# A four-stream decoder kernel: how the causal half of the linear attention's odd heads is made, how per-token scale rows are made, and the order of steps on the engines

### What does this kernel compute?

```python
def _L1_attn_ref(x, Wqkv, bqkv, Wout, bout, proj):
    ...
    q_prime = jax.nn.relu(jnp.einsum('bhtd,hdm->bhtm', qf, pf))
    k_prime = jax.nn.relu(jnp.einsum('bhtd,hdm->bhtm', kf, pf))
    k_cumsum = jnp.cumsum(k_prime, axis=2)
    kv_prod = jnp.einsum('bhtm,bhtd->bhtmd', k_prime, vf)
    kv_cumsum = jnp.cumsum(kv_prod, axis=2)
    context = jnp.einsum('bhtm,bhtmd->bhtd', q_prime, kv_cumsum)
    norm = jnp.einsum('bhtm,bhtm->bht', q_prime, k_cumsum)
    out = context / (norm[..., None] + 1e-06)
...
    def act_quant(x):
        scale = 127.0 / jnp.clip(jnp.max(jnp.abs(x), axis=-1, keepdims=True), 1e-05)
        return jnp.clip(jnp.round(x * scale), -128, 127) / scale
```

### What does the change do?

Four things. (1) The bar matmul of the odd heads' scores is gone: the scores are written alone, ScalarE applies Relu as before, and GpSimd then zeroes what lies above the diagonal in place in SBUF with `affine_select` (128x512, f32), 4 times for each half of the heads, 32 times in all. TensorE's denominators wait for this in place of ScalarE. (2) The two scale rows of each batch are made by transposes of the broadcast column, not by matmuls against the identity. (3) `KEEP` goes from 235 extra matmuls in 82 places to 26 in 24 places. (4) The turns of all five engines are new.

```diff
 TURNS = {
     "tensor":
-        "a8 b1 a4 b1 a6 b2 a2 b1 a13 b3 a1 b4 p1 a2 b1 a3 b2 a4 b1 a2 b1 a1 b1 a6 b1 a2 b1 a4 b1 a4 b2 a3 b1 a2 b2 a2 "
...
+        "a11 b1 a7 b2 a2 b1 a13 b3 a1 b2 p1 a2 b2 a2 b2 a11 b1 a1 b2 a8 b1 a5 b2 a2 b1 a2 b1 a2 b1 a1 b1 a1 b1 a1 b4 a1 "
...
     "gpsimd":
-        "a7 b3 a5 b4 a4 b2 a1 b2 a1 b1 a5 b1 a2 b3 a2 b2 a2 b1 a1 b4 a1 b1 a2 b1 a4 b2 a2 b3 a1 b4 a4 w1 b1 a1 b4 a5 "
-        "b1 a2 b12 a2 b2",
+        "a7 b2 a1 b1 a2 b1 a2 b2 a2 b1 a10 b2 a1 b3 a1 b2 a1 b2 a1 b1 a4 b1 a1 b6 a2 b1 a1 b1 a1 b4 a1 b1 a1 b1 a3 b1 a3 "
+        "b1 a2 b1 a4 b2 a1 b2 a1 b2 a1 b1 a5 b2 a2 b2 w1 b3 a1 b2 a5 b2 a1 b15 a1 b1 a1 b1",
...
 KEEP = {
-    "self.turn3 0 0": 1, "cross.q1 0 0": 3, "cross.turn3 0 0": 2, "sign.xT1 0 0": 1,
...
-    "perf.state.1 1 1": 1, "perf.score1.1 1 1": 1, "mlstm.gate 1 1": 1, "mlstm.out0 1 1": 1, "mlstm.out2 1 1": 5,
-    "mlstm.before3 1 1": 1, "mlstm.out3 1 1": 7, "quant.turn0 1 1": 4, "quant.row1 1 1": 4, "quant.topT 1 1": 5,
-    "quant.row2 1 1": 7, "quant.down0 1 1": 10
+    "quant.turn1 0 0": 1, "quant.topT 0 0": 1, "sign.xT0 0 1": 1, "perf.xT1 0 1": 1, "perf.spread.1 0 1": 1,
+    "mlstm.out3 0 1": 1, "quant.turn0 0 1": 1, "self.score1 1 0": 2, "perf.qk.0 1 0": 1, "perf.ft.1 1 0": 1,
+    "perf.score1.1 1 0": 1, "quant.down0 1 0": 1, "perf.xT1 1 1": 1, "perf.score3.0 1 1": 1, "perf.ft.1 1 1": 1,
+    "perf.state.1 1 1": 1, "mlstm.gate 1 1": 1, "mlstm.out0 1 1": 1, "quant.turn0 1 1": 1, "quant.turn1 1 1": 1,
+    "quant.hidden0 1 1": 1, "quant.taps0 1 0": 1, "quant.topT 1 1": 2, "quant.row2 1 1": 1
 }
...
+        s.masked = signal("odd_scores_masked", NC * PAIRS)
...
                     two = [s.banks["perf", n, c, "masked", 2 * j + i] for i in range(2)]
                     claim(s, n, f"perf.score{j}.{c}", two[1])
-                    for u in reversed(two):
+                    for u in two:
                         pe.wait_ge(*u.free)
-                        if u is two[1]:
-                            nc.tensor.matmul(u.bank[:, :], identb[:, :], bar_upper[:, :, :].rearrange("p a b -> p (a b)"),
-                                             start=True, stop=False, skip_group_check=True)
                     for t in range(NT):
                         here = slice(t * P, (t + 1) * P)
                         for i, u in enumerate(two):
                             rows, pair = slice(PM * i, PM * i + PM), taken[2 * j + i] // 2
-                            ins = nc.tensor.matmul(u.bank[:, here], s.kf[rows, pair, here], s.qf[rows, pair, here], start=(i == 0), stop=True,
+                            ins = nc.tensor.matmul(u.bank[:, here], s.kf[rows, pair, here], s.qf[rows, pair, here], start=True, stop=True,
                                                    tile_position=(PM * i, 0), skip_group_check=True)
...
                     for r in range(4 * g, 4 * g + 4):
-                        pe.wait_ge(*s.banks["perf", n, c, "masked", r].read)
+                        if r % 2 == 0:
+                            pe.wait_ge(*s.banks["perf", n, c, "masked", r].read)
+                        else:
+                            pe.wait_ge(*s.masked.at(n, c * PAIRS + r // 2))
...
                 for t in range(NT):
-                    ins = nc.tensor.matmul(u.bank[:, t * P:(t + 1) * P], column[:, t:t + 1].broadcast_to([P, P]), ident[:, :],
-                                           start=True, stop=True)
+                    ins = nc.tensor.transpose(u.bank[:, t * P:(t + 1) * P], column[:, t:t + 1].broadcast_to([P, P]), ident[:, :])
                 ins.then_inc(u.filled, 1)
...
+                for j in range(PAIRS):
+                    yield f"perf.mask{j}.{c}"
+                    r = 2 * j + 1
+                    pool.wait_ge(*s.banks["perf", n, c, "masked", r].read)
+                    scores = s.inner[:, r % 4, :].rearrange("p (t q) -> p t q", t=NT)
+                    nc.gpsimd.affine_select(out=scores, in_=scores, pattern=[[0, NT], [1, P]], compare_op=ALU.is_ge, fill=0.0, base=0,
+                                            channel_multiplier=-1).then_inc(s.masked.sem, 1)
```

More of the change, by code:

```diff
@@ L37 @@
     "tensor":
[8 rows of a table removed]
-    "vector":
[11 rows of a table removed]
-    "scalar":
[8 rows of a table removed]
[7 rows of a table added]
+    "vector":
[10 rows of a table added]
+    "scalar":
[7 rows of a table added]
     "gpsimd":
-        "a7 b3 a5 b4 a4 b2 a1 b2 a1 b1 a5 b1 a2 b3 a2 b2 a2 b1 a1 b4 a1 b1 a2 b1 a4 b2 a2 b3 a1 b4 a4 w1 b1 a1 b4 a5 "
-        "b1 a2 b12 a2 b2",
+        "a7 b2 a1 b1 a2 b1 a2 b2 a2 b1 a10 b2 a1 b3 a1 b2 a1 b2 a1 b1 a4 b1 a1 b6 a2 b1 a1 b1 a1 b4 a1 b1 a1 b1 a3 b1 a3 "
+        "b1 a2 b1 a4 b2 a1 b2 a1 b2 a1 b1 a5 b2 a2 b2 w1 b3 a1 b2 a5 b2 a1 b15 a1 b1 a1 b1",
     "sync":
-        "w2 a2 w4 b1 a1 w1 a1 b3 w1 a2 b1 a4 b2 a1 b4 a2 b2",
+        "w2 a1 b1 a1 w1 a1 w3 b3 a1 w2 b1 a5 b1 a2 b6 a2 b1",
 }
 KEEP = {
[19 rows of a table removed]
[5 rows of a table added]
 }
```

### What did one profiled run look like?

The page is one execution under the profiler, slowest core; times in us unless marked ns, Lnnn a source line. Parts: engine busy times, 40 slices in busy tenths (PEclk is TensorE's granted clock), DMA queues, the critical chain, the costliest instruction groups (busy, mean ns, idle before and its releaser), DMA issues.

```text
span 848.1 us, 15194 instructions
## 1 busy us (share of the span) xinstructions
PE 787.7 (93%) x6103; PEld 529.7 (62%) x6171; DVE 573.0 (68%) x1470; ACT 355.4 (42%) x641; POOL 150.0 (18%) x231
## 2 busy tenths in 40 slices
PE   9999999999999889999989999999999979988485
PEld 6766556755676756578754666677556756657233
DVE  2458634762476779968889945466356675788786
ACT  3854213342263237573338433244352233483162
POOL 5011102100015210031420020100026120014200
PEclk9999999999999999999999999999999999999698
DMA  9700000010010000111000030000000000000000
GB/s 354 277 2 1 1 1 0 2 26 2 1 51 26 27 2 2 34 67 51 26 1 1 2 98 1 3 1 2 1 1 1 2 2 2 1 1 2 0 25 26
DMA packets 12742, 23.80 MB, mean 28 GB/s; under 512 B 768, under 2 KB 7040, under 8 KB 12416
## 3 DMA queue, kind: packets, MB, share of 16 engines
q1 hardware_dynamic: 12672, 22.82, 7.8%
HBM read 20.72 MB, written 2.10 MB: 27 GB/s over the span
## 4 chain that ended last, share of the span: by engine, by line
PE 75%; DVE 15%; issue 4%; ACT 3%; POOL 2%; DMA 1%; SPq 0%; DVEq 0%; ACTq 0%; POOLq 0%
PE bank L758 13%; PE bank L568 6%; PE bank L576 5%; PE bank L602 5%; PE bank L623 4%; PE bank L856 4%; PE bank L1097 3%; PE bank L1059 3%; PE bank L554 3%; PE bank L768 3%; PE bank L744 2%; PE bank L837 2%; PE bank L803 2%; PE bank L706 2%; PE bank L561 2%
## 5 line engine op out<-in xcount | busy, mean ns | idle before, releaser
L2084 POOL TENSOR_TENSOR rstd<-rstd,minus_half 128x2 f32<-128x2 f32 x56 | 42.7, 763 | 472.5 <-DVE rstd L1195 472.4
L758 PE MATMUL bank<-work,f0w 128*128 128x512 f16 x512 | 115.5, 379 | 0.1
L758 PEld LDWEIGHTS bank<-work,f0w 128*128 128x128 f16 x512 | 49.3, 98 | 58.8 <-issue 1.6
L1405 DVE SCALAR_TENSOR_TENSOR work<-bank,work 128x512 f16<-128x512 f32 x64 | 42.7, 685 | 48.4 <-ACT work L1907 48.3
L1907 ACT ACTIVATE work<-bank 128x512 f16<-128x512 f32 x64 | 37.0, 597 | 67.1 <-PE bank L758 51.0
L554 PE MATMUL bank<-bar_upper,identb 128*128 128x512 bf16 x201 | 57.7, 398 | 6.9 <-ACT work L1932 2.7
L623 PE MATMUL bank<-work 128*128 128x256 f32 x208 | 50.0, 381 | 0.4 <-DVE work L1302 0.4
L1945 ACT ACTIVATE work<-bank 128x512 f32<-128x512 f32 x32 | 19.1, 596 | 60.9 <-PE bank L856 60.9
L1270 DVE TENSOR_REDUCE small<-bank 128x1 f32<-128x512 f32 (+3 forms) x32 | 18.7, 586 | 35.2 <-PE bank L604 32.2
L623 PEld LDWEIGHTS bank<-work 128*128 128x128 f32 x208 | 38.0, 190 | 7.0 <-issue 1.7
L554 PEld LDWEIGHTS bank<-bar_upper,identb 128*128 128x128 bf16 x235 | 22.3, 103 | 32.0 <-issue 9.2
(11 more groups left out here) (303 smaller groups left out, 1776.1 us busy)
## 6 DMA issues: line engine op xcount, KB each, us to landing
work<-in_mask SPq DMA_DIRECT2D x4, 1024.0 KB, 10.3
xT<-in_xT SPq DMA_DIRECT2D x4, 512.0 KB, 4.8
ctxT<-in_ctxT SPq DMA_DIRECT2D x4, 512.0 KB, 4.8
perf_w<-in_k SPq DMA_DIRECT2D x3, 512.0 KB, 10.1
perf_w<-in_perf_w SPq DMA_DIRECT2D x1, 1536.0 KB, 6.4
x<-in_x SPq DMA_DIRECT2D x2, 512.0 KB, 14.1
ctx<-in_w SPq DMA_DIRECT2D x2, 512.0 KB, 12.2
work<-in_w SPq DMA_DIRECT2D x1, 1024.0 KB, 11.9
```

The costliest lines, as they stand in the source:

```text
L758: ins = nc.tensor.matmul(u.bank[:, :], f0w1[:, k, m * P:(m + 1) * P], s.h1[part][:, k, :], start=(k == 0 and part == 0), stop=(k == NF - 1 ...
L1405: low_part(what, m, dst, number + m, lambda o, x, hi: nc.vector.scalar_tensor_tensor(out=o, in0=x, scalar=0.0, in1=hi, op0=ALU.max, op1=AL ...
L2084: nc.gpsimd.tensor_tensor(s.rstd[:, two], s.rstd[:, two], minus_half[:, 0:2], ALU.pow).then_inc(s.rstd_made.sem, 1)
```

### What were the times without the change?

| what | value |
|---|---|
| time, median of 3 runs | 850.7 us (850.16 to 853.18) |
| span of the profiled execution | 848.1 us |
| TensorE (PE) busy | 787.7 us, 93% |
| TensorE weight loads (PEld) busy | 529.7 us, 62% |
| VectorE (DVE) busy | 573.0 us, 68% |
| ScalarE (ACT) busy | 355.4 us, 42% |
| GpSimd (POOL) busy | 150.0 us, 18% |

### Did it help?

About level: a run takes 0.28% less time than it did.

The kernel after took 849.22 us (median of 20 runs, 847.55 to 850.75), the kernel before 851.62 us (20 runs on the same chips, 848.79 to 854.53). The ratio is 0.9972, 95% interval 0.9961 to 0.9983: 2.4 us, 0.3%. The forecast was 838 us.

The account below looks back on a forecast made before the run. TensorE was taken to bound the kernel (busy 93% of the span, 75% of the chain). At most 33 us come off (fillers 22, bars about 7, rows 4); two thirds return, leaving 12: 838 us, range 819 to 858.

Parts of the forecast that it names:

- Fillers on the path are worth 22 us of gain: TensorE: unused matmuls are 3% of the chain of waits, 25 us; cutting 209 of 235 takes 22 us off.
- Two thirds of the 33 us are given back: Linear attention, memory and tail: more half-speed time, plus VectorE waits, take back two thirds of 33 us, leaving 12.
- strongest way to the other side: TensorE-bound work: lower clock for some 60 us adds 30 us or more, about 858 us; slower by over 0.5%: 0.20.
- Bars and rows: 11 us at most: TensorE: removing 32 bar matmuls takes about 7 us off the path, making scale rows by transposes 4 us.
- GpSimd's selects are mostly hidden: Between ScalarE and denominators: 32 selects of at least 0.63 us, about 20 us, mostly hidden by the other stream's work.

### Why was the prediction wrong?

The direction was right, the size was not. The prediction was 838 us, 13 us faster; the kernel after was 2.4 us faster (849.22 against 851.62 us). Of the 11 us between forecast and result, 8.5 us were won back by keeping TensorE's clock up in two stretches of 18 us.

**The main cause.** The change cuts the unused matmuls from 235 to 26. These fillers kept TensorE busy through its pauses in the linear attention, and with them the granted clock stayed at full speed there, 2.4 GHz. With only them cut from the kernel before, the mean clock fell from 0.980 to 0.934 and the kernel became slower, 858.9 against 851.7 us. With 22 of them put back, in the two stretches of linear attention where the clock had dropped to its lower level (1.2 GHz) for over 15 us each, the clock there was 1.00 again and the time 848.3 us. The same 22 put into the kernel after gave 840.7 us in place of 849.2. One group of 24 matmuls took 5.31 us without them and 2.84 us with them. So 8.5 us of the missing gain lie in two stretches of 18 us each, where the clock was 0.53 in the kernel after.

The Trainium skill, in "TensorE: Matmul & The Clock Gate", section "Part 1: The HAM clock gate", says that the clock has the two levels 1.2 and 2.4 GHz and depends on how busy TensorE has lately been. The traces agree: eight matmuls of one shape took 1.14 us before the fall and 2.09 us behind two pauses. In its section "Terms" the page puts the penalty at about the time spent at the low level times one minus the clock ratio. As an estimate from that rule, the 34 us (2 x 0.47 x 36) that the kernel after spent at the low level in the two stretches would cost 17 us. Measured, filling the pauses there gave 8.5 us between the medians and 10.5 us between the two profiled executions. The measurement decides; TensorE was busy for 28.3 of these 36 us, and the rule counts its pauses as well.

**Step by step.**

- *Fillers on the path are worth 22 us of gain.* The prediction took their share of the chain of waits, 3% or 25 us, as what their removal gives, and then let other causes take a part back. This is the step that failed. Cutting them alone gave -7 us, not +22, a difference of 29 us. The clock in the two stretches is 10.6 us of it (858.9 to 848.3). Even with the clock kept up there, the fillers still cut were worth 3.2 us (851.5 to 848.3), where their share of the chain says 20. These are 17 us short, and what took them is open: more time at the lower level elsewhere (the mean clock was still 0.951 against 0.980) and waits that had been hidden in the fillers' time were not separated. A filler's share of the chain says what it costs, and nothing of the speed that it buys for the work behind it.
- *Two thirds of the 33 us are given back.* The prediction took at most 33 us off the path, 22 for the fillers and 11 for bars and rows, and let the lower clock and new waits take two thirds of it back. The cause was named rightly, more time at half speed in linear attention, memory and tail, but under-sized: all but 2.4 us of the 33 was given back. The prediction's strongest way to the other side was 60 us more at the lower level and 858 us; the clock did that, with 71 us more (105 less 34), and the time did not follow. The new order of steps, which the prediction gave no term of its own, is 6.1 us of the difference (855.3 to 849.2 with 26 fillers).
- *Bars and rows: 11 us at most.* With select and transposes alone, at the old order and with all fillers, the kernel took 845.3 us, 6.4 us less between the medians and 5.2 us by the ratio (3.0 to 7.5 us). The term was right in sign and about twice too large. Of its parts, the rows had been put at 4.9 us of TensorE after the change and took 5.9.
- *GpSimd's selects are mostly hidden.* Right: 32 selects of 0.65 us, and TensorE's weight loads waited for them 7 times, 3.0 us in all.
- *The new order.* With 26 fillers it gains 6.1 us (855.3 to 849.2); with 235 it loses 13.2 us (845.3 to 858.5). There the fillers, placed by the names of steps, take 4% of the chain in place of 2%, and 18 of them stand in one place where TensorE had no pause, which cost 4.9 us against the kernel after. The clock is lower too, 0.969 against 0.985, and its part was not separated.

By the runs, 851.7, less 6.4 for select and rows, plus 10.0 for the cut fillers, less 6.1 for the order gives 849.2 us. These are steps along one path from before to after, so they add up by construction and confirm nothing; taken in another order the parts are different (the fillers cost 7.2 us when cut first).

### What carries over to other kernels?

Before cutting idle-time work from TensorE, look at what runs behind each pause: where the path goes through TensorE right after it, the filler can buy speed; where TensorE has no pause, it costs its length. The table of fillers and the order of steps belong together, and one made for another order can be worse than a short one: the full table was worth 10.0 us in the old order (855.3 to 845.3) and cost 9.2 us in the new (849.2 to 858.5). A few put where the row of clock digits drops can do more than the full table: 22 put back took 10.6 us off (858.9 to 848.3), all 209 together 7.2 us (858.9 to 851.7). Look at the single runs too: the kernel after with these 22 has two executions in ten at a lower clock, 10 us longer.

### What did the hardware show that was not expected?

- Once it had fallen, the clock stayed low under load. With the fillers cut from the kernel before, TensorE was busy 3.78 of 6 us at 294 to 300 and 3.45 of 6 at 300 to 306 us, when the clock fell; it was then busy 5.13 and 6.00 of 6 us while the clock was 0.50 in both windows:

```profile
294.00:300.00 6.00, 3.78 (x86) 2.96 (x82) 4.73 (x13) 1.18 (x2) 3.25 (x4) 1.00 0.00 0
300.00:306.00 6.00, 3.45 (x17) 0.87 (x17) 3.19 (x9) 3.02 (x6) 0.36 (x9) 0.71 0.00 0
306.00:312.00 6.00, 5.13 (x42) 4.39 (x41) 5.07 (x16) 1.00 (x3) 0.00 (x0) 0.50 0.01 3
312.00:318.00 6.00, 6.00 (x32) 5.38 (x33) 1.71 (x9) 0.59 (x1) 0.00 (x0) 0.50 0.00 0
```

- A transpose in f32 has half of the records of the matmul against the identity that it replaces, and quicker weight loads (a median of 137 ns in place of 190). The two views by line, before and after:

```profile
L1066 PEld LDWEIGHTS bank<-ident,small x64: 185/190/192, 313.1 to 830.3; 128*128 128x128 f32 x64
```

```profile
L1050 PEld LDWEIGHTS bank<-ident,small x32: 133/137/232, 321.9 to 831.2; 128*128 128x128 f32 x32
```

- GpSimd's select on 128x512 took 0.63 us for bf16 in the kernel before and a median of 0.63 us for f32 in the kernel after: here the width of the elements made no difference.
